# Sixteen-head low-rank attention on one core: shared buffer for queries and keys, score matmuls of two heads on row halves, row maxima from scaling passes, and another order on ScalarE

**Profile.** The page is one execution under the profiler, slowest core; times in us unless marked ns, Lnnn a source line. Parts: engine busy times, 40 slices in busy tenths (PEclk is TensorE's granted clock), DMA queues, the critical chain, the costliest instruction groups (busy, mean ns, idle before and its releaser), DMA issues.

```text
span 618.9 us, 9180 instructions
## 1 busy us (share of the span) xinstructions
PE 523.3 (85%) x3440; PEld 358.4 (58%) x3440; DVE 389.3 (63%) x833; ACT 302.1 (49%) x654; POOL 74.7 (12%) x61
## 2 busy tenths in 40 slices
PE   4689999789789899878999896888999997557993
PEld 3456675355456355546456684777897795244452
DVE  3675556966455787435566487787777675684335
ACT  2667882416761245773369387767554451012110
POOL 0023140200000100000014511222000000100000
PEclk9989999899999999999999997899999999776997
DMA  5661220000000000000500301211660044830001
GB/s 183 213 198 59 80 95 0 0 1 2 0 1 0 1 1 2 1 0 1 203 2 2 111 26 35 94 45 35 220 244 2 1 137 146 261 136 1 1 0 35
DMA packets 28556, 39.85 MB, mean 64 GB/s; under 512 B 2016, under 2 KB 24544, under 8 KB 28384
## 3 DMA queue, kind: packets, MB, share of 16 engines
q1 hardware_dynamic: 28512, 39.26, 18.8%
HBM read 38.73 MB, written 0.52 MB: 63 GB/s over the span
## 4 chain that ended last, share of the span: by engine, by line
PE 56%; DVE 26%; ACT 11%; issue 4%; DMA 1%; POOL 0%; SPq 0%; DVEq 0%; ACTq 0%; POOLq 0%
PE ps L516 8%; PE ps L545 7%; PE ps L645 4%; PE ps L530 4%; PE ps L657 4%; PE ps L547 3%; PE ps L784 2%; PE ps L809 2%; ACT ctx_tr L1028 2%; DVE small L1454 2%; DVE ptl L1458 2%; PE ps L620 2%; PE ps L441 2%; DVE small L1453 2%; PE ps L364 1%
## 5 line engine op out<-in xcount | busy, mean ns | idle before, releaser
L516 PE MATMUL ps<-ctx_tr,qtl 128*128 128x512 f16 x384 | 92.7, 386 | 4.8 <-ACT arena L957 3.4
L957 ACT ACTIVATE arena<-ps 128x512 f32<-128x512 f32 x64 | 37.9, 595 | 52.6 <-PE ps L516 52.5
L516 PEld LDWEIGHTS ps<-ctx_tr,qtl 128*128 128x128 f16 x384 | 37.1, 99 | 45.1 <-issue 5.8
L545 PE MATMUL ps<-ctx_nat,pth 128*128 128x512 f16 x172 | 58.6, 380 | 0.3 <-DVE ptl L1358 0.3
L1344 DVE TENSOR_REDUCE mx<-arena 128x1 f32<-128x512 f32 x64 | 43.3, 682 | 22.2 <-ACT arena L957 21.9
L1028 ACT ACTIVATE ctx_tr<-ps,small 128x256 f32<-128x256 f32 x64 | 29.7, 469 | 55.8 <-DVE small L1454 55.8
L942 ACT ACTIVATE arena<-arena,small 128x512 f32<-128x512 f32 x64 | 45.8, 716 | 11.2 <-DVE small L1353 11.2
L657 PE MATMUL ps<-arena,ctx_tr 128*128 128x256 f16 x384 | 47.2, 273 | 0.1
L547 PE MATMUL ps<-ctx_nat,ptl 128*128 128x256 f16 x172 | 46.9, 273 | 0.0
L1108 POOL TENSOR_TENSOR rstd<-mv,col 128x2 f32<-128x2 f32 x12 | 9.2, 767 | 304.7 <-DVE mv L1196 304.7
L530 PE MATMUL ps<-const,arena 128*128 128x128 f32 x256 | 39.3, 276 | 7.7 <-ACT arena L942 7.2
(11 more groups left out here) (259 smaller groups left out, 1096.8 us busy)
## 6 DMA issues: line engine op xcount, KB each, us to landing
work<-in_ctx SPq DMA_DIRECT2D x16, 512.0 KB, 3.9
ctx_nat<-in_w_e SPq DMA_DIRECT2D x8, 1024.0 KB, 7.3
ctx_tr<-in_w_e SPq DMA_DIRECT2D x6, 1024.0 KB, 11.2
work<-in_w_vo SPq DMA_DIRECT2D x8, 512.0 KB, 3.8
ctx_nat<-in_w_l SPq DMA_DIRECT2D x4, 512.0 KB, 5.4
arena<-in_w_e SPq DMA_DIRECT2D x2, 1024.0 KB, 7.2
wts<-in_rows SPq DMA_DIRECT2D x1, 1024.0 KB, 5.8
arena<-in_w_a SPq DMA_DIRECT2D x1, 768.0 KB, 5.3
```

The costliest lines, as they stand in the source:

```text
L516: mm = pe.matmul(ps[:, n % 2, :], qtl[:, qh, d, u * P:(u + 1) * P], CT[:, d, kh, k0:k0 + CH], start=(i == 0 and d == 0), stop=(i == 2 and ...
L545: pe.matmul(ps[:, acc, :], PH[j % PRING][:, i * P:(i + 1) * P], CN[:, t].rearrange("p h d -> p (h d)"), start=(c == 0 and i == 0), stop=Fa ...
L957: act.activation(S[:, n % SRING, :], ps[:, n % 2, :], ACT.Copy).then_inc(s("score_copied"), 1)
```

**Timings so far.**

| stretch, us | what runs | PE busy | VectorE busy | ScalarE busy | GpSimd busy | granted clock |
|---|---|---|---|---|---|---|
| 355.0 to 380.1 | projection | 20.23 | 21.14 | 21.01 | 4.15 | 0.98 |
| 380.1 to 420.0 | heads, with VO preparation | 35.06 | 29.26 | 28.17 | 10.39 | 0.84 |
| 420.0 to 460.0 | heads, VO preparation ends | 37.69 | 30.74 | 23.97 | 4.62 | 1.00 |
| 460.0 to 507.3 | heads, and the entry of the last part | 46.24 | 35.29 | 21.92 | 0.69 | 1.00 |

**Reference program.**

```python
def _L1_attn_ref(x, Q, K, VO):            # x (2, 256, 256), Q, K (16, 64, 256), VO (16, 256, 256)
    dim = x.shape[-1]
    xq = jnp.einsum('btd,hrd->bthr', x, Q)
    xk = jnp.einsum('bud,hrd->buhr', x, K)
    scores = jnp.einsum('bthr,buhr->bthu', xq, xk) / sqrt(dim)
    attn = jax.nn.softmax(scores, axis=3)
    return jnp.einsum('bthu,bud,hde->bte', attn, x, VO)

x = x + _L1_attn_ref(_layernorm(x, axis=-1), L1_attn_Q, L1_attn_K, L1_attn_VO)
```

**Patch.** Queries and keys go to one float16 buffer of the projection's own layout, so the projection has one 128x512 copy and one 128x512 subtraction for each pair of heads in place of three each, and the zero rows and GpSimd's clearing are gone. The score matmuls of two heads are issued alternately, one on rows 0 to 63 and one on rows 64 to 127, into two banks, every second step; they now wait for the exponents of both heads of the pair before. The row maximum, one reduction and a small scaling, becomes two passes that scale a 128x256 block by -1/16 and keep the minimum in an accumulator (their full result goes to a scratch buffer). ScalarE does `hi5` of head i-2 ahead of `exp5` of head i.

```diff
--- before.py
+++ after.py
@@ -198,14 +198,14 @@
 
         wl_stage = ctx_nat[:, 0:4096].rearrange("p (j n) -> p j n", j=H5 // 2)
         wl = ctx_nat[:, 4096:8192].bitcast(F16).rearrange("p (j h n) -> p j h n", j=H5 // 2, h=2)
-        QL5 = ctx_tr[:, 0:4096].bitcast(F16).rearrange("p (h j n) -> p h j n", h=2, j=H5 // 2)
-        KL5 = ctx_tr[:, 4096:12288].bitcast(F16).rearrange("p (h j e n) -> p h j e n", h=2, j=H5 // 2, e=2)
+        QK5 = ctx_tr[:, 0:8192].bitcast(F16).rearrange("p (h j i n) -> p h j i n", h=2, j=H5 // 2, i=2)
         xl5 = [a.bitcast(F16).rearrange("p (h t d) -> p h t d", h=2, t=2) for a in (wts[:, 0:512], ctx_tr[:, 12800:13312])]
         xT5 = work[:, 2560:3584].bitcast(F16).rearrange("p (h c n) -> p h c n", h=2, c=DC)
         P5 = ctx_tr[:, 14336:15360].rearrange("p (r t u) -> p r t u", r=2, t=2)
         oT5 = ctx_tr[:, 15360:16384].bitcast(F16).rearrange("p (r h c n) -> p r h c n", r=2, h=2, c=DC)
         vo = arena[:, :].bitcast(F16).rearrange("p (n h c d) -> p n h c d", n=H5, h=2, c=DC)
         vo_stage = work[:, 0:2048].rearrange("p (h c n) -> p h c n", h=4, c=DC)
+        neg5 = work[:, 2048:2560].bitcast(F16).rearrange("p (r t u) -> p r t u", r=2, t=2)
         nb5, l5 = small[:, 40:44].rearrange("p (r t) -> p r t", r=2), small[:, 44:48].rearrange("p (r t) -> p r t", r=2)
 
 
@@ -612,15 +612,19 @@
                         if n == 2:
                             turn_norm("l", 1)
                 def scores5(i):
-                    h, b = i % H5, i // H5
-                    if i >= 2:
-                        pe.wait_ge(s("l_exp"), 2 * (i - 1))
+
+                    b, j = i // H5, i % H5 // 2
+                    if i:
+                        pe.wait_ge(s("l_exp"), 2 * i)
                     for t in range(2):
                         for n, (qh, kh) in enumerate(((0, 0), (0, 1), (1, 0))):
-                            mm = pe.matmul(ps[:, i % 2, t * SEQ:(t + 1) * SEQ],
-                                           QL5[:, qh, h // 2, b * SEQ + t * P:b * SEQ + (t + 1) * P],
-                                           KL5[:, kh, h // 2, h % 2, b * SEQ:(b + 1) * SEQ], start=(n == 0), stop=(n == 2))
-                    mm.then_inc(s("l_score"), 1)
+                            for e in range(2):
+                                r = slice(64 * e, 64 * e + 64)
+                                mm = pe.matmul(ps[:, e, t * SEQ:(t + 1) * SEQ],
+                                               QK5[r, qh, j, 0, b * SEQ + t * P:b * SEQ + (t + 1) * P],
+                                               QK5[r, kh, j, 1, b * SEQ:(b + 1) * SEQ], start=(n == 0), stop=(n == 2))
+                                if (t, n) == (1, 2):
+                                    mm.then_inc(s("l_score%d" % e), 1)
 
                 def turn5(i):
                     pe.wait_ge(s("l_norm"), i + 1)
@@ -661,10 +665,9 @@
 
                 early = enter_last()
                 pe.wait_ge(s("l_lo"), H5)
-                pe.wait_ge(s("l_zero"), 4)
                 pe.wait_ge(s("l_x_lo"), B)
                 for i in range(2 * H5 + 4):
-                    if i < 2 * H5:
+                    if i < 2 * H5 and i % 2 == 0:
                         scores5(i)
                     if 0 <= i - 2 < 2 * H5:
                         turn5(i - 2)
@@ -1009,11 +1012,7 @@
                     for j in range(H5 // 2):
                         n = b * (H5 // 2) + j
                         act.wait_ge(s("l_proj"), n + 1)
-                        act.activation(QL5[:, 0, j, cols], ps[:, n % 4, 0:SEQ], ACT.Copy)
-                        for e in range(2):
-                            r = slice(64 * e, 64 * e + 64)
-                            o = act.activation(KL5[r, 0, j, e, cols], ps[r, n % 4, SEQ:2 * SEQ], ACT.Copy)
-                        o.then_inc(s("l_hi"), 1)
+                        act.activation(QK5[:, 0, j, :, cols], bank(n % 4, a=2), ACT.Copy).then_inc(s("l_hi"), 1)
                         if n == 2:
                             x_hi(1)
                             xT_hi(1)
@@ -1021,7 +1020,7 @@
                             vo_hi((n - 7) // 2)
 
                 def exp5(i):
-                    act.wait_ge(s("l_max"), i + 1)
+                    act.wait_ge(s("l_max"), 2 * i + 2)
                     if i >= 2:
                         act.wait_ge(s("l_pt"), i - 1)
                     for t in range(2):
@@ -1041,10 +1040,10 @@
                     act.activation(oT5[:, i % 2, 0], bank(4 + i % 2, a=DC), ACT.Copy).then_inc(s("l_ot_hi"), 1)
 
                 for i in range(2 * H5 + 4):
+                    if 0 <= i - 2 < 2 * H5:
+                        hi5(i - 2)
                     if i < 2 * H5:
                         exp5(i)
-                    if 0 <= i - 2 < 2 * H5:
-                        hi5(i - 2)
                     if 0 <= i - 3 < 2 * H5:
                         oT(i - 3)
                     if i + 3 < H5:
@@ -1139,12 +1138,6 @@
                 pool.wait_ge(s("wl_hi"), j + 1)
                 pool.tensor_tensor(wl[:, j, 1], wl_stage[:, j], wl[:, j, 0], ALU.subtract).then_inc(s("wl_lo"), 1)
 
-            pool.wait_ge(s("score"), 2 * NJ)
-            for h in range(2):
-                for e in range(2):
-                    r = slice(64 * e, 64 * e + 64)
-                    pool.memset(KL5[r, h, :, 1 - e, :].bitcast(U32), 0).then_inc(s("l_zero"), 1)
-                    pool.wait_ge(s("l_zero"), 2 * h + e + 1)
             layernorm("l", 1)
             for h in range(H5):
 
@@ -1433,25 +1426,22 @@
                 dve.wait_ge(s("l_x_lo"), 1)
                 for _ in layernorm("l", 1):
                     pass
-                dve.wait_ge(s("l_zero"), 4)
                 for b in range(B):
                     cols = slice(b * SEQ, (b + 1) * SEQ)
                     for j in range(H5 // 2):
                         n = b * (H5 // 2) + j
                         dve.wait_ge(s("l_hi"), n + 1)
-                        dve.tensor_tensor(QL5[:, 1, j, cols], ps[:, n % 4, 0:SEQ], QL5[:, 0, j, cols], ALU.subtract)
-                        for e in range(2):
-                            r = slice(64 * e, 64 * e + 64)
-                            o = dve.tensor_tensor(KL5[r, 1, j, e, cols], ps[r, n % 4, SEQ:2 * SEQ], KL5[r, 0, j, e, cols], ALU.subtract)
-                        o.then_inc(s("l_lo"), 1)
+                        dve.tensor_tensor(QK5[:, 1, j, :, cols], bank(n % 4, a=2), QK5[:, 0, j, :, cols], ALU.subtract)\
+                            .then_inc(s("l_lo"), 1)
                         if n == 2:
                             x_lo(1)
                             x_turned(1)
 
                 def max5(i):
-                    dve.wait_ge(s("l_score"), i + 1)
-                    link(dve.tensor_reduce(nb5[:, i % 2, :], bank(i % 2, a=2), AX.X, ALU.max))
-                    dve.tensor_scalar(nb5[:, i % 2, :], nb5[:, i % 2, :], -1.0 / 16, None, ALU.mult).then_inc(s("l_max"), 1)
+                    dve.wait_ge(s("l_score%d" % (i % 2)), i // 2 + 1)
+                    for t in range(2):
+                        dve.tensor_scalar(neg5[:, i % 2, t, :], ps[:, i % 2, t * SEQ:(t + 1) * SEQ], -1.0 / 16, 3.0e38, ALU.mult, ALU.min,
+                                          accum_out=nb5[:, i % 2, t:t + 1]).then_inc(s("l_max"), 1)
 
                 def lo5(i):
                     dve.wait_ge(s("l_pt_hi"), i + 1)
```

**Forecast.** Bounds: VectorE's backlog at the projection's end, a circle of waits through VectorE and ScalarE while VO is prepared, TensorE later. 3 + 8 + 5 = 16 us off gave 605.5 us, range 597 to 614.

**Outcome.** The edit saved 3.2% of the run time.

The changed kernel takes 604.95 us (median of four, 603.29 to 606.94) against 622.86 us (621.44 to 626.93) for the kernel before: ratio 0.9682, 95% interval 0.9640 to 0.9724. By the medians that is 17.9 us less. The profiled execution took 606.94 us with a span of 605.2 us, the slowest of the four; its span is 13.7 us shorter than the one before.

A forecast was written before the change was run, and what follows sets the result against it.

The forecast's parts named there:

- the circle of waits: While VO is prepared, the new order on ScalarE takes a head from 4.46 to 3.7 us; 8 us off.
- the row halves: Later heads, bound by TensorE: side by side, 0.33 us off each of about 18 heads; 5 us after doubt.
- the projection: Before the first scores: fewer passes remove VectorE's backlog, which left TensorE idle for 4.22 us; about 3 us off.
- The start of the loop: First scores: clock need not fall, perhaps 1 us gained, taken back by the wait for a whole pair's exponents.
- The way to the other side: In the loop, TensorE waits about 1.5 us for each of 16 pairs; about 634 us; chance of slower 0.04.

**Why the prediction was right, and which step in it was not.**

The forecast was 605.5 us, the measured time 604.95 us. The sum was 16 us; the stages of the two traces give 16.6 us, and the medians 17.9 us. That they come so close is partly luck. Of the 16.6 us some 7.4 us are the circle of waits (8 us forecast), 5.4 us the row halves (5 us forecast, with too much for a head and too few heads), 2.3 us the projection (3 us forecast), and about 1.5 us came from the order on ScalarE in a stretch where the forecast had nothing for it.

**The main cause.** The largest part of the gain lies in the first 11 heads of the loop, while the VO matrices are prepared. There the kernel before took 4.46 us for a head where TensorE needed 3.71 us. A circle of waits ran through the row maximum, its small scaling, the exponent, ScalarE's high half, VectorE's two low halves and the next maximum, and the scaling of two elements was held up to 1.08 us by GpSimd's 1.15 us pass. The change takes that stretch from 48.61 to 39.81 us, 8.8 of the 16.6 us that the stages account for; the maximum by passes alone takes it to 41.19 us, so 7.4 us are the circle, and the rest is the row halves. Each of two parts of it does most of this alone: the kernel before with only the new order on ScalarE took 615.53 us against 624.23 us, and with only the maximum by passes 614.44 us.

**The circle, forecast 8 us: close in size, wrong in what was credited.** The forecast said that with the new order "the circle is cut", and counted the passes only as VectorE's work, dearer than the reduction. With the order alone a head took 3.98 us, because a second circle takes over: exponent, high half of the mix behind it on ScalarE, its low half, next maximum, and the scaling, held for 1.08 us. With the passes alone a head took 3.71 us, TensorE's own time, although the order was the old one. The passes remove the one VectorE instruction over SBUF that GpSimd held between maximum and exponent; the hold moves to the normalisation (1.03 us for its two passes, 0.62 us otherwise), which nobody waits for at once. Putting the old maximum back into the changed kernel cost 5.1 us, 4.2 of them in this stretch, and putting the old order back cost 4.0 us, none of it here. In the kernel with only the new order the held scaling starts 0.10 us after GpSimd's pass and ends 0.02 us after it, while passes that read PSUM are not held: the new ones kept their 0.42 us beside GpSimd, and a 128x512 subtraction at 390.26 us of the changed kernel its 0.69 us. The page "SBUF — State Buffer" of the Trainium skill (SBUF: two separate sides), on the port pair that VectorE and GpSimd share, says that this pair is an exclusive lock for a whole instruction, so that the loser fully blocks. The trace agrees in that the held scaling ended 0.02 us after GpSimd's pass.

**What the order is for.** Its worth in the finished kernel lies mostly later: where the entry of the last part adds VectorE passes of 0.6 to 0.7 us, the old order puts them in a circle of 3.55 us that has no room against TensorE's 3.51 us. With the old order heads 11 to 31 took 76.06 us in place of 73.59 us, and the start of the loop 0.9 us more. The kernel before had the same loss: two heads took 4.04 and 4.80 us there, and 3.71 us each once it got the new order. The forecast took TensorE alone as the bound of this stretch, and had nothing for it.

**The row halves, forecast 0.33 us for a head if they ran side by side, 5 us after a discount for the doubt: the mechanism was right, the price of a head was too large.** Two matmuls on different halves start 3 to 4 ns apart. With the 12 matmuls of a pair issued one head after the other, and nothing else altered, the kernel took 608.43 us, 3.5 us more. But a head gained 3.71 - 3.51 = 0.20 us, since entering and leaving the 64-row matmuls costs 0.24 us for a pair: 6 steps saved of 0.109 us are 0.65 us, less 0.24 is 0.41 us, and the traces show 7.42 - 7.02 = 0.40 us. For the 20 heads from 11 to 31 that is 4.0 us; the other 1.45 us of that stretch are close to the 1.6 us that the order alone took off it in the kernel before. The forecast counted some 18 heads and left out those that run while VO is prepared: there the kernels with the passes and the old order took 41.19 us on full rows and 39.63 us on row halves, about 1.5 us more of gain. The page "TensorEngine Tiling (Array Packing)" of the Trainium skill (Key Properties) says that a change of the tiling mode drains TensorE. The trace agrees: the weight load idles 0.21 us at either end. The page "TensorE: Matmul & The Clock Gate" of the Trainium skill (Why this matters for your kernels) has small-K matmuls on distinct row groups start within 4 ns of one another. The 3 to 4 ns here agree.

**The projection, forecast 3 us: right.** One copy and one subtraction for each pair of heads in place of three each removed most of the backlog: TensorE's idle time ahead of the first scores went from 4.22 to 1.41 us. The stage fell from 26.89 to 24.64 us in the profiled execution, in which the granted clock was 0.79 from 352 to 360 us, around the first projection matmuls (1.00 in the kernel before), and to 23.05 or 23.06 us in three kernels with the same projection and a clock of 1.00 there. So the term was 2.3 us in the profiled execution and 3.8 us at the clock of before. With the copies and subtractions in pieces again the kernel took 608.48 us, 3.5 us more, though the zero rows and GpSimd's clearing stayed away.

**The start of the loop, forecast to cancel out: right in the sum, with larger parts.** 8.89 us before, 8.80 us after. The forecast said that the clock need not fall, worth 1 us. With the shorter gap ahead of them the first twelve scores did run at the full clock (0.83 us in the trace, 2.74 us before). But then TensorE stood idle for 4.01 us (0.76 us before) until the exponents of both first heads were done, and the clock fell all the same: the next twelve took 1.46 us at a granted clock of 0.50, the lower level. Between 380 and 395 us it was 0.66, and 0.57 in the kernel before.

**The way to the other side didn't come.** It had TensorE waiting at every pair for the second head's exponent. It did so once, at the start. From 388.69 us to the last heads the chain of waits is TensorE's alone: the exponent of the second head ends while TensorE mixes and multiplies earlier heads.

**What to carry to other kernels.**

When a stage is bound by a circle of waits across engines, follow it once more with the proposed cut made: a second circle through the same engines may be only a little shorter, and an instruction that is in both is the better one to remove. Ask of a tiny VectorE instruction over SBUF whether GpSimd is at work at that moment: a scaling of two elements took 1.08 us beside a GpSimd pass of 1.16 us and 0.17 us otherwise, and folding it into a pass over PSUM freed the stage. Price pairs of row halves at the matmuls saved less the cost of going in and out of the narrow shape, which came once for each group of twelve here; larger groups were not tried.

**What was not expected of the hardware.**

- Going from 128-row matmuls to 64-row ones and back cost 0.24 us in all (steps of 0.205, 0.200 and 0.164 us, where the steps of the kernel before are 0.109 us).
- With the two heads of a pair issued in turn, the second head's first matmul still started beside the first head's third, ahead (read by their steps) of three matmuls that stand before it in the program, and the twelve took 0.99 us and not 1.31 us in the chain of waits (0.76 us in alternation).
- A VectorE pass of 128x256 from PSUM with an accumulator took 0.42 us and 0.08 us for reading the accumulator, but the next started 0.35 us after it, so two cost 0.69 us, as much as the one 128x512 reduction (0.68 us) without its scaling.
